# Expert weights split in chunks on GpSimd inside the attention loop, kept in DRAM, with SBUF laid out by hand

## The edit

The weights' split moves to GpSimd, in 16 chunks of 128 x 512, two in each of the iterations 5 to 12. The sync engine loads a chunk, GpSimd copies it to the high part and subtracts for the low part, and both are stored in a new DRAM tensor. During the last two pairs and right after them the sync engine loads high part, low part and the down weights to SBUF, piece by piece, as attention's buffers come free. The three operations on the weights after attention (ScalarE, VectorE, GpSimd) are gone. SBUF offsets of attention and expert buffers are written out; the buffers of the expert loop and of the returned rows no longer lie in the raw weights. GpSimd's loop over iterations is unrolled.

```diff
+GU_COLS = 512
+NWEIGHTS = 9
+NGU = E * 2 * F // GU_COLS
+GU_FIRST = 5
+GU_END = GU_FIRST + NGU // 2
...
+        gu_dram = dram("gu_dram", [2, P, E * 2 * F])
...
+        gu_chunk, gu_chunk_hi, gu_chunk_lo = (at(2 * i * K, name, [P, GU_COLS], dt) for i, (name, dt) in enumerate(
+            (("gu_chunk", F32), ("gu_chunk_hi", F32R), ("gu_chunk_lo", F32R))))
...
+            def store_chunk(n):
+                sp.wait_ge(gu_chunk_low, n + 1)
+                for part, chunk in enumerate((gu_chunk_hi, gu_chunk_lo)):
+                    sp.dma_start(gu_dram[part, :, chunk_cols(n)], chunk[:].bitcast(F32)).then_inc(gu_chunk_stored, 16)
+
+            def load_chunk(n):
+                if n == 0:
+
+                    for par in range(2):
+                        sp.wait_ge(stack_loaded[par], NSTACK * IPB)
+                sp.dma_start(gu_chunk[:], gu_raw[:, chunk_cols(n)]).then_inc(gu_chunk_loaded, 16)
...
+                    if 0 < (n := 2 * (it - GU_FIRST) + par) <= NGU:
+                        store_chunk(n - 1)
+                    if 0 <= n < NGU:
+                        load_chunk(n)
...
-            sp.wait_ge(head_added, 4 * NPAIR)
-            sp.dma_start(gu_raw[:], gu_w).then_inc(weights_loaded[0], 16)
-            sp.dma_start(down_sb[:], down_w).then_inc(weights_loaded[1], 16)
...
+            sp.wait_ge(gu_chunk_stored, 32 * NGU)
+            sp.wait_ge(stack_loaded[1], NSTACK * ITERS)
+            load_gu(0, slice(0, 2))
+            sp.wait_ge(scores_ready, 8 * (NPAIR - 1))
+            load_gu(0, slice(2, 4))
+            sp.wait_ge(pv_done, 8 * (NPAIR - 1))
+            load_gu(0, slice(4, 6))
+            sp.wait_ge(pv_done, 8 * NPAIR - 3)
+            load_gu(0, slice(6, 8))
+            load_gu(1, slice(0, 2))
+            sp.wait_ge(pv_done, 8 * NPAIR - 2)
+            load_gu(1, slice(2, 6))
+            sp.wait_ge(pv_done, 8 * NPAIR - 1)
+            load_gu(1, slice(6, 8))
+            load_down(slice(0, 4))
+            sp.wait_ge(pv_done, 8 * NPAIR)
+            load_down(slice(4, 8))
...
+            def split_chunk(it, par):
+
+                n = 2 * (it - GU_FIRST) + par
+                need(pool, gu_chunk_loaded, 16 * n + 16)
+                need(pool, gu_chunk_stored, 32 * n)
+                pool.tensor_copy(gu_chunk_hi[:], gu_chunk[:]).then_inc(gu_chunk_high, 1)
+                need(pool, gu_chunk_high, n + 1)
+                pool.tensor_tensor(gu_chunk_lo[:], gu_chunk[:], gu_chunk_hi[:], ALU.subtract).then_inc(gu_chunk_low, 1)
...
                     row_root("res", res_step, N_RES * m + 3, res_root, 4 * m)
+                if GU_FIRST <= low < GU_END:
+                    split_chunk(it, 0)
+                if (m := item(it, low, 4)) is not None:
                     row_root("res", res_step, N_RES * m + 7, res_root, 4 * m + 2)
-
-            each_iteration(pool, iteration)
+                if GU_FIRST <= low < GU_END:
+                    split_chunk(it, 1)
+
+            for it in range(ITERS):
+                iteration(it, it)
...
-            pool.wait_ge(gu_hi_ready, 1)
-            pool.tensor_tensor(gu_lo[:, E // 2:, :], gu_raw[:, E // 2:, :], gu_hi[:, E // 2:, :], ALU.subtract).then_inc(gu_lo_pool, 1)
...
-            pe.wait_ge(gu_lo_ready, 1)
-            pe.wait_ge(gu_lo_pool, 1)
-            pe.wait_ge(weights_loaded[1], 16)
+            pe.wait_ge(weights_loaded, 16 * NWEIGHTS)
...
-                if which == 0:
-                    act.wait_ge(weights_loaded[0], 16)
-                    act.activation(gu_hi[:], gu_raw[:], ACT.Copy).then_inc(gu_hi_ready, 1)
...
-            dve.wait_ge(gu_hi_ready, 1)
-            dve.tensor_tensor(gu_lo[:, 0:E // 2, :], gu_raw[:, 0:E // 2, :], gu_hi[:, 0:E // 2, :], ALU.subtract).then_inc(gu_lo_ready, 1)
-
+            dve.wait_ge(gu_chunk_stored, 32 * NGU)
```

More of the change, by code:

```diff
@@ L1 @@
+import math
 import concourse.bass as bass
@@ L66 @@
 CONSTS = 15
+ARENA = 161 * 1024
+GU_COLS = 512
[3 more added lines that the diff above has]
+GU_END = GU_FIRST + NGU // 2
 ACC_CLEARED = 7
@@ L140, in build @@
         gate_wt_sb = sb("gate_wt_sb", [P, E])
[L143 to L159, removed]
+        arena = -(-nc.sbuf_base // 64) * 64
+        K = 1024
+        def at(offset, name, shape, dt=F32):
+            return nc.alloc_sbuf_tensor_at(name, shape, dt, offset=arena + offset)
@@ new lines, in laid_out, with place @@
+        def laid_out(offset, end):
+            spot = [offset]
+            def place(name, shape, dt=F32):
+                t = at(spot[0], name, shape, dt)
+                spot[0] += -(-math.prod(shape[1:]) * (2 if dt == BF16 else 4) // 32) * 32
+                assert spot[0] <= end, name
+                return t
+            return place
+        xt = [[at((8 * b + 4 * part) * K, f"xt{b}_{part}", [P, T], F32R) for part in range(2)] for b in range(NB)]
+        own = (32 * K, 128 * K)
+        stack_l = [at(own[i], f"stack_l{i}", [P, T], F32R) for i in range(2)]
@@ new lines, in build @@
+        stack_r = [at(own[i] + 4 * K, f"stack_r{i}", [P, T], F32R) for i in range(2)]
+        val_hi = [at(own[i] + 8 * K, f"val_hi{i}", [P, TB, C], F32R) for i in range(2)]
+        val_lo = [at(own[i] + 12 * K, f"val_lo{i}", [P, TB, C], F32R) for i in range(2)]
+        e_hi = [at((48 + 16 * i) * K, f"e_hi{i}", [P, 4, HALF], F32R) for i in range(RING)]
+        e_lo = [at((56 + 16 * i) * K, f"e_lo{i}", [P, 4, HALF], F32R) for i in range(RING)]
+        e_full = at(112 * K, "e_full", [P, 2, 4, HALF])
@@ L160, in build @@
+        w_all = at(144 * K, "w_all", [P, H, C])
+        ctx_t = at(152 * K, "ctx_t", [P, 2, 2, HALF])
+        place = laid_out(160 * K, ARENA)
+        w_mean = place("w_mean", [P, H])
+        one_zero = place("one_zero", [P, 2, TB])
+        z_inv = place("z_inv", [P, 2, TB])
+        gu_chunk, gu_chunk_hi, gu_chunk_lo = (at(2 * i * K, name, [P, GU_COLS], dt) for i, (name, dt) in enumerate(
+            (("gu_chunk", F32), ("gu_chunk_hi", F32R), ("gu_chunk_lo", F32R))))
         halves = lambda t: t[:].rearrange("p (a t) -> p a t", t=HALF)
@@ L167, in build @@
         by_rows = lambda t: t.rearrange("p a (n c) -> p (a n) c", c=C)
[L168 to L176, removed]
-        z_t_flat = z_t[:].rearrange("p a t -> p (a t)")
-        work = [sb(f"work{i}", [P, NT, E]) for i in range(2)]
-        pick = [sb(f"pick{i}", [P, NT, E]) for i in range(TOPK)]
@@ L180, in build @@
[L180 to L187, removed]
+        gu_hi = at(24 * K, "gu_hi", [P, E, 2 * F], F32R)
@@ new lines, in build @@
+        gu_lo = at(56 * K, "gu_lo", [P, E, 2 * F], F32R)
+        down_sb = at(88 * K, "down_sb", [P, E, FB, C])
+        back = [at((104 + 16 * k) * K, f"back{k}", [P, NT, C]) for k in range(TOPK)]
+        silu_g, inner, inner_t = ([at((104 + 4 * k + 2 * i) * K, f"{name}{i}", [P, F])[:] for i in range(2)]
+                                  for k, name in enumerate(("silu_g", "inner", "inner_t")))
+        zn = at(136 * K, "zn", [P, NTAIL, C])
+        z_t = at(142 * K, "z_t", [P, 2, T])
+        z_t_flat = z_t[:].rearrange("p a t -> p (a t)")
@@ new lines, in build @@
+        place = laid_out(0, 20 * K)
+        work = [place(f"work{i}", [P, NT, E]) for i in range(2)]
+        pick = [place(f"pick{i}", [P, NT, E]) for i in range(TOPK)]
+        picked = place("picked", [P, NT, E], BF16)
+        top = [place(f"top{i}", [P, NT]) for i in range(TOPK)]
+        comb = [place(f"comb{i}", [P, NT]) for i in range(TOPK)]
+        slot_f = [place(f"slot_f{i}", [P, NT]) for i in range(TOPK)]
+        slot_i = [place(f"slot_i{i}", [P, NT], I32) for i in range(TOPK)]
+        slot_low = [place(f"slot_low{i}", [P, NT], I32) for i in range(TOPK)]
@@ L188, in build @@
+        slot_col = place("slot_col", [P, TOPK, NT])
+        slot_tile = place("slot_tile", [P, TOPK, NT])
         slot_hot = [z_t_flat.bitcast(BF16)[:, i * CHUNK * P:(i + 1) * CHUNK * P].rearrange("p (n s) -> p n s", s=P)
                     for i in range(HOT_RING)]
[L190 to L203, removed]
@@ L204, in build @@
-        tile_e_pad = sb("tile_e_pad", [P, 2 * UNROLL + NTILE + 3 * UNROLL])
-        pack_f = [sb(f"pack_f{i}", [P, NPACK]) for i in range(2)]
-        pack = sb("pack", [P, NPACK], I32)
-        rows, rows_t, y_sb = ([zn[:, k * UNROLL + i, :] for i in range(UNROLL)] for k in range(3))
-        rows_hi = [sb(f"rows_hi{i}", [P, P], F32R)[:] for i in range(UNROLL)]
-        rows_lo = [sb(f"rows_lo{i}", [P, P], F32R)[:] for i in range(UNROLL)]
-        gu_flat = gu_raw[:].rearrange("p e f -> p (e f)")
@@ L213, in build @@
-        silu_g, inner, inner_t = ([gu_flat[:, (2 * k + i) * F:(2 * k + i + 1) * F] for i in range(2)] for k in range(3))
-        back = [gu_flat[:, k * NT * C:(k + 1) * NT * C].rearrange("p (n c) -> p n c", c=C)
-                for k in range(TOPK)]
+        tile_hot = [place(f"tile_hot{i}", [P, CHUNK, NTILE], BF16) for i in range(HOT_RING)]
+        scan = [place(f"scan{i}", [P, NT, E]) for i in range(2)]
+        over = place("over", [P, E, NT])
```

(42 more changed lines are left out.)

## What the kernel has to compute

```python
def _L0_attn_ref(x, weight):            # x is 4 x 1024 x 128, NUM_HEADS = 16
    y = x.reshape(b, t, nh, hs).transpose(0, 2, 1, 3)
    scores = jnp.einsum('bhtk,bhsk->bhts', y, y) / math.sqrt(hs)
    attn = jax.nn.softmax(scores, axis=-1)
    o = jnp.einsum('bhts,bsc->bhtc', attn, x)
    o = o.transpose(0, 2, 1, 3).reshape(b, t, nh * c)
    return o @ weight

def _L0_ffn_ref(x, ...):                # HIDDEN = 128, INTER = 512, NUM_EXPERTS = 8, TOP_K = 2
    h = x + jnp.einsum('bsh,oh->bso', _layer_norm(x, ln1_g, ln1_b), attn_w)
    t = _layer_norm(h, ln2_g, ln2_b).reshape(-1, H)
    logits = jnp.einsum('th,eh->te', t, gate_w)
    top_vals, top_idx = jax.lax.top_k(logits, TOP_K)
    rw = jax.nn.softmax(top_vals, axis=-1)
    ...
    for e in range(NUM_EXPERTS):
        g = jnp.einsum('th,ih->ti', t, gate_proj[e])
        u = jnp.einsum('th,ih->ti', t, up_proj[e])
        oe = jnp.einsum('ti,hi->th', jax.nn.silu(g) * u, down_proj[e])
        out = out + comb[:, e:e + 1] * oe
    return h + out.reshape(B, S, H)

x = x + _layernorm(_L0_attn_ref(_layernorm(x), weight))
x = x + _layernorm(_L0_ffn_ref(_layernorm(x), ...))
```

## The kernel as it stood

| what | us |
|---|---|
| median of three runs | 1388.44 |
| the profiled execution: its own time | 1388.97 |
| the profiled execution: its span in the trace | 1387.1 |
| TensorE busy (matmuls) | 1242.9 (90%) |
| VectorE busy | 1108.3 (80%) |
| ScalarE busy | 1106.8 (80%) |
| GpSimd busy | 281.5 (20%) |

### Profiler output for the unedited kernel

The page is one execution under the profiler, slowest core; times in us unless marked ns, Lnnn a source line. Parts: engine busy times, 40 slices in busy tenths (PEclk is TensorE's granted clock), DMA queues, the critical chain, the costliest instruction groups (busy, mean ns, idle before and its releaser), DMA issues.

```text
span 1387.1 us, 22295 instructions
## 1 busy us (share of the span) xinstructions
PE 1242.9 (90%) x6759; PEld 962.7 (69%) x6760; DVE 1108.3 (80%) x2023; ACT 1106.8 (80%) x1004; POOL 281.5 (20%) x321
## 2 busy tenths in 40 slices
PE   2799999999999999999999999999993249999970
PEld 1577777777777777777777777777773238888860
DVE  6888888888899898989889998989887874444338
ACT  5899999999999989999899999999981136666645
POOL 6400000000000000000000000000002465666645
PEclk9999999999999999999999999999997559999995
DMA  7421111232211222122222322122104001111125
GB/s 177 149 42 31 31 30 30 61 71 39 45 32 31 35 61 65 31 40 40 43 40 30 82 43 34 30 34 36 29 5 182 23 12 41 47 46 47 45 63 152
DMA packets 45887, 72.92 MB, mean 53 GB/s; under 512 B 11696, under 2 KB 32304, under 8 KB 45328
## 3 DMA queue, kind: packets, MB, share of 16 engines
q1 hardware_dynamic: 41296, 63.02, 21.8%
q0 software_dynamic: 4544, 9.32, 2.4%
HBM read 25.70 MB, written 11.99 MB: 27 GB/s over the span
## 4 chain that ended last, share of the span: by engine, by line
PE 87%; DVE 8%; ACT 1%; POOL 1%; DMA 1%; issue 1%; SPq 0%; ACTq 0%; DVEq 0%
PE ps_acc L640 37%; PE ps_acc L647 17%; PE ps_acc L661 8%; PE ps_s L616 8%; PE ps_s L825 7%; PE ps_acc L813 4%; PE ps_acc L806 2%; DVE acc L1020 1%; DVE tile_hot L1302 1%; DVE z_t L1300 1%; DVE e_hi L1171 1%; DVE stats L1010 1%; PE ps_acc L833 1%; DMA gu_raw<-back_dram 1%; DVE work L1248 1%
## 5 line engine op out<-in xcount | busy, mean ns | idle before, releaser
L1183 DVE TENSOR_TENSOR e_lo<-e_full,e_hi 128x2048 fp32r<-128x2048 f32 x256 | 586.1, 2290 | 77.4 <-ACT e_hi L922 74.5
L914 ACT ACTIVATE e_full<-ps_s 128x2048 f32<-128x2048 f32 x256 | 482.0, 1883 | 73.6 <-PE ps_s L616 60.8
L640 PE MATMUL ps_acc<-e_hi,val_hi 128*128 128x512 f32 x1024 | 431.1, 421 | 0.0
L640 PE MATMUL ps_acc<-e_hi,val_lo 128*128 128x512 f32 x1024 | 405.3, 396 | 0.0
L922 ACT ACTIVATE e_hi<-e_full 128x1536 fp32r<-128x1536 f32 x256 | 381.0, 1488 | 8.8
L647 PE MATMUL ps_acc<-e_lo,val_hi 128*128 128x512 f32 x1024 | 278.3, 393 | 0.0
L640 PEld LDWEIGHTS ps_acc<-e_hi,val_hi 128*128 128x128 f32 x1024 | 193.0, 189 | 90.9 <-issue 54.7
L647 PEld LDWEIGHTS ps_acc<-e_lo,val_hi 128*128 128x128 f32 x1024 | 192.9, 188 | 45.2
L640 PEld LDWEIGHTS ps_acc<-e_hi,val_lo 128*128 128x128 f32 x1024 | 193.5, 189 | 34.9
L1069 DVE SCALAR_TENSOR_TENSOR acc<-ps_acc,z_inv,acc 128x128 f32 (+1 forms) x512 | 144.0, 344 | 2.3
L1171 DVE CAST e_hi<-e_full 128x512 fp32r<-128x512 f32 x256 | 115.6, 452 | 34.2 <-ACT e_full L914 20.1
(11 more groups left out here) (186 smaller groups left out, 1151.6 us busy)
## 6 DMA issues: line engine op xcount, KB each, us to landing
stack_l<-xt SPq DMA_DIRECT2D x256, 64.0 KB, 2.4
stack_r<-xt SPq DMA_DIRECT2D x256, 64.0 KB, 2.5
gu_raw<-gu_w SPq DMA_DIRECT2D x1, 4096.0 KB, 12.7
val_hi<-xn_dram SPq DMA_DIRECT2D x6, 512.0 KB, 3.3
val_lo<-xn_dram SPq DMA_DIRECT2D x6, 512.0 KB, 4.3
x_sb<-x SPq DMA_DIRECT2D x4, 512.0 KB, 5.8
xn_dram<-e_hi SPq DMA_DIRECT2D x4, 512.0 KB, 4.5
down_sb<-down_w SPq DMA_DIRECT2D x1, 2048.0 KB, 17.2
```

Source lines behind the costliest of these rows:

```text
L640: pe.matmul(ps_acc[half][:, head, :], v[par][:, s, :], e_hi[k % RING][:, u, :], start=(i == 0 and head not in begun), stop=False)
L914: act.activation(e_full[:, k % 2], ps_s[:], ACT.Exp, scale=SCALE).then_inc(exp_done, 1)
L1183: dve.tensor_tensor(lo[:], full, hi[:], ALU.subtract).then_inc(split_done, 1)
```

## On the chip

Change in run time: +1.8%.

The changed kernel takes 1413.41 us (median of 6 runs, 1411.22 to 1414.70) against 1388.41 us before: the ratio is 1.0177, with a 95% interval of 1.0164 to 1.0190. It is 25.0 us slower. The profiled execution has a span of 1411.2 us against 1387.1, so 24.1 us more.

A forecast was written before the change was run, and what follows sets the result against it. The prediction took TensorE to bound attention and a serial VectorE chain the stretch after it. Old time less the shortened comparison plus TensorE waits: 1388.4 - 6.2 + 1.3 = 1383.5 us, range 1381.0 to 1388.5.

The forecast's parts named there:

- What the step after attention gives back: Between attention and expert loop: VectorE's first comparison, held by GpSimd's weight subtraction, shortens from 6.59 to 0.42, saving 6.2 us.
- VectorE's own half of the subtraction: After attention: lasts 4.43 us, ends 1.59 us before VectorE could go on anyway; removing it gains nothing.
- The weights were there in time: Weight loads for the expert loop: they were hidden and stay so, no time added.
- What the splits cost: In attention: copy and subtraction 1.0 us each per chunk; occasional TensorE waits, 1 to 2 us allowed over eight iterations.
- what is added: In attention: 16 chunks, two per iteration, each a GpSimd copy and subtraction; at most 4 us of VectorE per iteration.
- VectorE's 6.1 us of idle time per iteration: In attention: 64.0 - 57.9 us per iteration, in which the splits' 4 us fit on average.
- Its way to a slower kernel: Second chunks beside the head sums: TensorE waits 1 us per chunk, giving 1398 us; slower by over 0.2%: chance 0.09.

## Review

### Why the prediction was wrong

The prediction was 1383.5 us, and 1413.41 was measured. The main cause: in six attention iterations the store of the normalised rows is queued on the sync engine behind the store of a weight chunk, which waits for GpSimd's split, and the split waits for a VectorE result that comes immediately ahead of VectorE's own wait for that row store. VectorE needs that row store before it may overwrite a single buffer, stands still for 7.3 to 8.4 us each time (45.4 us in all), and TensorE then waits 4.1 to 5.2 us (26.1 us in all). With the row store issued ahead of the chunk store and everything else kept, the kernel took 1374.66 us instead of 1413.41; with late row stores alone put into the kernel before, it took 1424.85 instead of 1388.40.

- **What the step after attention gives back: right.** The prediction took 6.2 us from a comparison on VectorE that lasted 6.59 us beside GpSimd's weight subtraction and 0.42 later. The stretch became 6.5 us shorter, and the comparison takes 0.42 us. The logits, for which VectorE waits, came 37.3 us after attention's last reciprocal before and 37.0 after, so dropping VectorE's own half of the subtraction gave 0.3 us, near the nothing that was predicted for it. The weights were there in time, as predicted: TensorE's wait at the start of the expert loop ends with VectorE's list and lasts 5.9 us in both kernels. That VectorE was held by GpSimd is borne out twice: before, the comparison ended at 1092.85 us, 0.3 us after GpSimd's subtraction; in a run that changed only attention's buffer addresses and kept the old split it took 6.05 us and ended 0.3 us after that subtraction again. The Trainium skill, page "SBUF — State Buffer", section "Who interferes with whom", says that "A DVE instruction with two SBUF inputs contends with a GpSimd instruction that reads SBUF"; the trace agrees with its 6.59 us beside GpSimd and 0.42 without, as the comparison reads both inputs from SBUF, and GpSimd's subtraction reads SBUF too.
- **What the splits cost: priced on the wrong path.** The sum had 1 to 2 us for GpSimd taking VectorE's time in attention. That price was too high: with the row store moved ahead no wait of TensorE is listed between 380 and 900 us, although a chunk there takes GpSimd 0.61 us for the copy and 1.30 for the subtraction at the median (2.67 and 3.22 at most), together close to the 2.0 us that the prediction estimated for the two. In two windows of 260 us VectorE is busy 6.0 and 5.7 us longer there than with the new buffer addresses alone, an estimated 1.5 to 1.9 us for each iteration that has chunks, where the prediction let it lose up to 4.
- **The step that failed: what is added was counted as work, and not as order.** The prediction added up engine time, found that it fits into VectorE's 6.1 us of idle time per iteration, and stopped. It never followed the sync engine's program, whose new waits for GpSimd stand ahead of a store that VectorE needs. The runs show that wait at 45.4 us on VectorE, and 38.75 us of the kernel's time, in place of the 1 to 2 us that the prediction allowed for its eight iterations with chunks. Its way to a slower kernel, VectorE falling behind beside the head sums, named another mechanism and 1398 us.
- **What the waits cost beyond themselves.** Six waits of TensorE make 26.1 us, but removing them gave 38.75, so 12.6 us, or 2.1 us each, are lost behind them. Four stretches of 5 us of the changed kernel show how, around the wait of TensorE that ends at 788.93 us (columns: TensorE, weight loads, VectorE, ScalarE, GpSimd busy, granted clock, DMA share, GB/s):

```profile
780.00:785.00 5.00, 3.76 (x18) 2.37 (x16) 1.34 (x4) 0.90 (x1) 0.00 (x0) 1.00 0.90 184
785.00:790.00 5.00, 1.04 (x5) 0.57 (x6) 4.96 (x12) 2.97 (x2) 0.00 (x0) 0.61 0.90 100
790.00:795.00 5.00, 5.00 (x20) 4.02 (x20) 4.96 (x6) 4.46 (x4) 0.00 (x0) 0.71 0.93 238
795.00:800.00 5.00, 5.00 (x30) 3.87 (x30) 4.55 (x7) 3.73 (x4) 0.00 (x0) 1.00 0.04 15
```

  TensorE was idle and comes back at a granted clock of 0.61 and 0.71 on average, a mix of its two levels of 1.2 and 2.4 GHz (0.5 and 1.0), with 20 matmul rows in a full stretch instead of 30; at 795 us the clock is full again. All six waits show it: in the first 2 us behind them the granted clock is 0.50 to 0.63, and it is full again 4 to 8 us after TensorE resumes. The share of the clock not granted in the 12 us behind each wait, read in stretches of 2 us, adds up to 2.4, 1.7, 1.7, 3.3, 2.0 and 1.7 us. By this estimate that is 12.8 us, about the 12.6 that is to be explained.
- **A gain that the prediction didn't count.** The hand layout itself makes the kernel 6.1 us faster: with only the addresses of attention's buffers changed, it took 1382.05 us instead of 1388.16. The prediction gave the layout no term. With the 6.5 us from the stretch after attention it makes 12.6 of the 13.6 us by which the kernel with the row store moved ahead is faster than the kernel before (1374.66 against 1388.29).

Together, for attention's end: 38.6 us later by the waits (1080.06 against 1041.43 us with the row store moved) and 6.7 earlier by the rest of the change (1041.43 against 1048.16), for which the layout alone is enough (1041.32); that is the 31.9 us that the profile shows. Less 6.5 us after it, and less 1.3 us from there to the end, that is the 24.1 us of the span. The cause of the 1.3 us stays open: this last part took 248.6 us in the changed kernel and 248.8 to 250.0 in the kernels with the old expert buffers.

### What to carry to other kernels

The sync engine here issues transfers for several consumers and works through its program in order: a new wait in it delayed the transfers behind it, at 38.75 us for six row stores. Before work is put into idle time, go through that program line by line and ask for each later transfer who waits for it, and whether the new wait ends only after that consumer has moved on. Where a buffer is single, as the rows' buffer here, put its store first; and measure a layout by itself, since it can change the time on its own (6.1 us here).

### What the runs showed of the hardware that was not expected

- TensorE's pace changed with the SBUF addresses of attention's buffers. With the high and low parts of the exponentials taking turns, and one pair's values far from the other's, the matmuls of the high part with the low values take 393 ns in place of 395 and those of the low part 390 in place of 393, and attention ends 6.9 us earlier; shifting all of attention's buffers by 32 bytes does nothing (1388.42 us). The Trainium skill, page "SBUF — State Buffer", section "SBUF: two separate sides", says that "PE, ACT, and DVE's dedicated pair never wait on anyone". By that rule no other engine's access could make the difference; the measured difference stands, and its cause stays open.
- A VectorE wait of 2.9 us six times cost nothing (1388.40 us), while six waits of about 7.4 us cost 6.1 us each (1424.85 us): the kernel absorbs some 3 us, and of the longer wait it pays 3.9 us in TensorE's wait (23.5 / 6) and 2.2 us behind it.
